# Row maxima of two query tiles in one VectorE instruction over a two-bank PSUM tensor

**Profiler page.** One profiled execution on the slowest core, in us unless ns is written; L12 is line 12 of the kernel. 1 busy time (PEld: TensorE's weight loads), 2 busy tenths in 40 slices (PEclk: granted clock), 3 DMA queues, 4 the chain that ended last, 5 costly groups with the idle time before them and its releaser, 6 DMA issues.

```text
span 563.8 us, 10988 instructions
## 1 busy us (share of the span) xinstructions
PE 533.5 (95%) x2761; PEld 442.2 (78%) x2761; DVE 473.5 (84%) x830; ACT 411.0 (73%) x745; POOL 95.5 (17%) x114
## 2 busy tenths in 40 slices
PE   3649999999999999999999999999999999999996
PEld 3438788887998888888888888888888888888884
DVE  6745899997655999999999999999999999999983
ACT  2734788884213888888888888888888888888885
POOL 6330787001211845000000020000000110000000
PEclk9676999999999999999999999999999999999999
DMA  5796866563555566555555565555555655555600
GB/s 149 188 234 165 186 170 164 123 149 92 151 140 147 161 162 155 126 123 121 122 122 128 130 167 130 130 125 123 121 124 121 164 124 122 124 130 130 147 22 19
DMA packets 63861, 76.59 MB, mean 136 GB/s; under 512 B 8896, under 2 KB 36576, under 8 KB 63840
## 3 DMA queue, kind: packets, MB, share of 16 engines
q1 hardware_dynamic: 62176, 72.14, 54.3%
q0 software_dynamic: 1664, 4.20, 2.3%
HBM read 11.29 MB, written 4.72 MB: 28 GB/s over the span
## 4 chain that ended last, share of the span: by engine, by line
PE 91%; DVE 3%; DMA 3%; SPq 1%; issue 1%; ACT 1%; ACTq 0%
PE M L1014 10%; PE OUT L1042 10%; PE SC L1027 10%; PE OUT L1041 10%; PE SC L1028 10%; PE OUT L1043 10%; PE OUT L1071 10%; PE OUT L1102 3%; PE OUT L1103 3%; PE OUT L1104 3%; PE OUT L1168 2%; PE M L1168 2%; DMA w_cur<-W 2%; PE M L1087 1%; DMA qk_raw<-in_L_attn_K 1%; PE SC L1157 1%
## 5 line engine op out<-in xcount | busy, mean ns | idle before, releaser
L823 DVE TENSOR_REDUCE negmax<-M 128x1 fp32r<-128x512 f32 x256 | 170.2, 685 | 33.7 <-PE M L1014 30.1
L668 ACT ACTIVATE probs<-SC 128x1024 f32<-128x1024 f32 x128 | 133.2, 1041 | 73.2 <-PE SC L1028 73.2
L832 DVE TENSOR_TENSOR p_lo<-probs,p_hi 128x1024 fp32r<-128x1024 f32 x128 | 155.3, 1213 | 2.0 <-ACT p_hi L677 1.9
L677 ACT ACTIVATE p_hi<-SC 128x1024 fp32r<-128x1024 f32 x128 | 133.9, 1046 | 0.0
L1014 PE MATMUL M<-k_hl,q_hh 128*128 128x512 f32 x256 | 98.9, 428 | 5.1 <-DMA k_hl<-lo_made 3.8
L1027 PE MATMUL SC<-q_hh,k_hl 128*128 128x512 f32 x256 | 101.5, 397 | 0.2 <-issue 0.2
L1028 PE MATMUL SC<-q_ml,k_1h 128*128 128x512 f32 x256 | 101.0, 395 | 0.0
L1042 PE MATMUL OUT<-p_hi,xa_cur 128*128 128x512 f32 x252 | 99.9, 396 | 0.0
L1041 PE MATMUL OUT<-p_hi,xa_cur 128*128 128x512 f32 x252 | 99.5, 395 | 0.0
L1043 PE MATMUL OUT<-p_lo,xa_cur 128*128 128x512 f32 x252 | 99.3, 394 | 0.0
L661 ACT ACTIVATE y_sb<-OUT,rden 128x128 f32<-128x128 f32 x256 | 80.3, 374 | 2.7 <-DVE rden L839 2.6
(11 more groups left out here) (168 smaller groups left out, 564.6 us busy)
## 6 DMA issues: line engine op xcount, KB each, us to landing
q_hh<-hi_made SPq DMA_DIRECT2D x124, 128.0 KB, 2.3
k_hl<-hi_made SPq DMA_DIRECT2D x62, 128.0 KB, 2.3
k_hl<-lo_made SPq DMA_DIRECT2D x62, 128.0 KB, 2.4
q_ml<-lo_made SPq DMA_DIRECT2D x62, 128.0 KB, 2.4
k_1h<-hi_made SPq DMA_DIRECT2D x62, 128.0 KB, 2.4
w_cur<-W SPq DMA_DIRECT2D x60, 128.0 KB, 2.0
w_cur<-in_L_ffn_w SPq DMA_DIRECT2D x16, 256.0 KB, 3.0
xa_cur<-xa POOLq DMA_DIRECT2D x8, 256.0 KB, 2.6
```

Source lines behind the costliest of these rows:

```text
L668: act.activation(probs[half][:, :], SC[half][:, :], ACT.Exp, scale=SCALE)
L677: act.activation(p_hi[s.par][:, half * 2:half * 2 + 2, :].rearrange("p n t -> p (n t)"), SC[half][:, :], ACT.Exp, scale=SCALE).then_inc(p_ ...
L823: dve.tensor_reduce(negmax[s1.par][:, j % 2, j // 2 * 32:j // 2 * 32 + 1], M[j % 2][:, :], AX.X, ALU.max, negate=True).then_inc(max_ok, 1)
L832: dve.tensor_tensor(lo, probs[half][:, :], hi.bitcast(fp32), ALU.subtract).then_inc(p_lo_ok, 1)
```

**Old kernel.**

- time, median of 3 runs: 565.08 us (563.15 to 565.64)
- span of the profiled execution: 563.8 us
- mean granted TensorE clock: 0.973
- TensorE matmul busy: 533.5 us (95%)
- TensorE weight load busy: 442.2 us (78%)
- VectorE busy: 473.5 us (84%)
- ScalarE busy: 411.0 us (73%)
- VectorE maxima reductions, 256: 170.2 us, 685 ns each

**Computes.**

```python
xq = jnp.einsum('btd,hrd->bthr', x, Q)
xk = jnp.einsum('bud,hrd->buhr', x, K)
scores = jnp.einsum('bthr,buhr->bthu', xq, xk) / sqrt(dim)
attn = jax.nn.softmax(scores, axis=3)
return jnp.einsum('bthu,bud,hde->bte', attn, x, VO)
...
x = L0_attn_x
xn = _layernorm(x, axis=-1)
x = x + _L0_attn_ref(xn, ...) + _L0_ffn_ref(xn, ...)
```

**Patch.** The two banks M become one tensor MM of two banks, and M[0] and M[1] are its halves. On TensorE the maxima products are issued in two pairs: the first pair where it stood, the second pair where the third product stood, ahead of the scores of the second half. A pair signals once, after its second product. VectorE reduces a pair with one instruction over 128x1024, and signals once. The second pair waits for the reduction of the first pair, and the first product of the first pair now waits for the shift copies of the previous head. Counts of the semaphore max_ok are adapted in two more places.

```diff
@@ -141,7 +141,8 @@
 
 
         SC = [bank("SC0", 2), bank("SC1", 2)]
-        M = [bank("M0"), bank("M1")]
+        MM = bank("M", 2)
+        M = [MM[:, 0:512], MM[:, 512:1024]]
         OUT = [bank("OUT0"), bank("OUT1")]
         SCbank = [SC[n // 2][:, (n % 2) * 512:(n % 2) * 512 + 512] for n in range(4)]
         WT = [OUT[1], OUT[0], M[0], M[1]]
@@ -813,15 +814,16 @@
                 s = Step(quad, k)
                 s2, s1, a4 = Step(quad, k - 2), Step(quad, k + 1), Step(quad, k + 4)
 
-                def maxima(tiles):
-                    for j in tiles:
-                        dve.wait_ge(m_made, s1.n * NT + j + 1)
-                        if j == 0 and not s1.at_least(2):
-                            dve.wait_ge(pad_ok, 10)
-                        elif j == 0:
-                            dve.wait_ge(shift_made, s1.n - 1)
-                        dve.tensor_reduce(negmax[s1.par][:, j % 2, j // 2 * 32:j // 2 * 32 + 1], M[j % 2][:, :], AX.X, ALU.max,
-                                          negate=True).then_inc(max_ok, 1)
+                def maxima(pair):
+
+                    dve.wait_ge(m_made, s1.n * 2 + pair + 1)
+                    if pair == 0 and not s1.at_least(2):
+                        dve.wait_ge(pad_ok, 10)
+                    elif pair == 0:
+                        dve.wait_ge(shift_made, s1.n - 1)
+                    dve.tensor_reduce(negmax[s1.par][:, :, pair * 32:pair * 32 + 1].rearrange("p i o -> p (i o)"),
+                                      MM[:, :].rearrange("p (i t) -> p i t", i=2), AX.X, ALU.max,
+                                      negate=True).then_inc(max_ok, 1)
 
                 def low_part(half):
                     dve.wait_ge(p_hi_ok, s.n * 2 + half + 1)
@@ -840,12 +842,12 @@
                                    OUT[j][:, 0:2 * (D + 1)].rearrange("p (n e) -> p n e", n=2)[:, :, D:D + 1]).then_inc(rden_ok, 1)
 
                 if s1.real():
-                    maxima(range(0, 2))
+                    maxima(0)
                 if s2.real():
                     reciprocals(0)
                     reciprocals(1)
                 if s1.real():
-                    maxima(range(2, NT))
+                    maxima(1)
                 if s.real():
                     low_part(0)
                 if s1.real():
@@ -995,24 +997,23 @@
                 s2, before, s1 = Step(quad, k - 2), Step(quad, k - 1), Step(quad, k + 1)
                 a3, a4 = Step(quad, k + 3), Step(quad, k + 4)
 
-                def maxima(tiles):
-
-                    for j in tiles:
-                        if j == 0:
-                            pe.wait_ge(q_hh_in[s1.slot], (s1.quad + 1) * 32)
-                            pe.wait_ge(k_hl_in[s1.slot], (s1.quad + 1) * 32)
-                            if s.real():
-                                pe.wait_ge(max_ok, s.n * NT + NT - 1)
-                            else:
-                                pe.wait_ge(w_ok, 4)
-                        elif j == 1:
-                            if s1.at_least(1):
-                                pe.wait_ge(shift_ok, s1.n)
-                                pe.wait_ge(shift_rest_ok, s1.n)
+                def maxima(pair):
+                    if pair == 0:
+                        pe.wait_ge(q_hh_in[s1.slot], (s1.quad + 1) * 32)
+                        pe.wait_ge(k_hl_in[s1.slot], (s1.quad + 1) * 32)
+                        if s.real():
+                            pe.wait_ge(max_ok, s.n * 2 + 2)
                         else:
-                            pe.wait_ge(max_ok, s1.n * NT + j - 1)
-                        pe.matmul(M[j % 2][:, :], q_hh[s1.slot][:, j * P:(j + 1) * P], k_hl[s1.slot][:, :],
-                                  start=True, stop=True).then_inc(m_made, 1)
+                            pe.wait_ge(w_ok, 4)
+                        if s1.at_least(1):
+                            pe.wait_ge(shift_ok, s1.n)
+                            pe.wait_ge(shift_rest_ok, s1.n)
+                    else:
+                        pe.wait_ge(max_ok, s1.n * 2 + 1)
+                    for i in range(2):
+                        j = pair * 2 + i
+                        last = pe.matmul(M[i], q_hh[s1.slot][:, j * P:(j + 1) * P], k_hl[s1.slot][:, :], start=True, stop=True)
+                    last.then_inc(m_made, 1)
 
                 def scores(half):
 
@@ -1073,16 +1074,14 @@
                         if n % 2 == 1:
                             last.then_inc(y_made, 1)
                 if s1.real():
-                    maxima(range(2, 3))
+                    maxima(1)
                 if s.real():
                     scores(1)
-                if s1.real():
-                    maxima(range(3, NT))
                 if before.real() and s.real():
                     values(0)
                 if s1.real():
 
-                    pe.wait_ge(max_ok, s1.n * NT + NT)
+                    pe.wait_ge(max_ok, s1.n * 2 + 2)
                     for i in range(2):
                         last = pe.matmul(M[1][0:33, i * P:(i + 1) * P], negmax[s1.par][:, i, :], ident_r[:, :], start=True, stop=True)
                     last.then_inc(shift_made, 1)
@@ -1137,7 +1136,7 @@
                     last.then_inc(place_made, 1)
                 elif part == "experts":
                     before_experts = 4 * EXPERTS_AT
-                    pe.wait_ge(max_ok, NT * (before_experts + 1))
+                    pe.wait_ge(max_ok, 2 * (before_experts + 1))
 
                     def transpose_rows(e, q):
                         if not (isinstance(e, int) and e < 2):
```

**Forecast.** TensorE was taken to bound the kernel, with nothing saved there; a stall of about 0.07 us a step over 62 steps added 4.3 us, hence 569.4 us, range 564.3 to 577 us.

**Effect.** New time over old: 1.0103, so slower.

| | before | after |
|---|---|---|
| time, median of the runs taken together | 565.35 us (563.15 to 565.64) | 570.0 us (568.88 to 572.84) |
| ratio | 1 | 1.0103 (95% interval 1.007 to 1.0136) |
| span of the profiled execution | 563.8 us | 567.0 us |
| VectorE busy | 473.5 us | 472.1 us |
| maxima reductions | 256 of 685 ns | 128 of 1221 ns |

What follows compares the result with a forecast made beforehand.

Steps and rivals of the forecast that it cites:

- TensorE sets the end and nothing is saved on it: TensorE's timeline, without a gap at 7.31 us a head's step: no product is removed, so 0 us saved.
- The joint reduction takes 1.2 us and saves hardly 0.1 us a pair: VectorE: one reduction over 128x1024 estimated at 1.2 us, against 1.28 us for two in a row.
- With VectorE unmoved the third product would be 0.21 us late: TensorE's third maxima product: waiting for both reductions, released at 317.75 instead of starting at 317.54, 0.21 us late.
- The 0.1 us that the forecast estimated for weight load and pipeline: TensorE at the third product: an estimated 0.1 us of weight load and pipeline exposed by the wait, added to 0.02-0.07 us.
- Part comes back: VectorE reaches the low parts up to 0.3 us earlier; ScalarE's high part lets only 0.14 to 0.19 us count.
- The next step's stall is smaller, so 0.07 us a step is left: A TensorE stall doesn't delay ScalarE's chain begun ahead, so about 0.07 us a step remains, 4.3 us over 62 steps.
- The earlier place of the fourth product costs nothing: TensorE: the fourth product delays the second half's scores by 0.23 us, unseen by ScalarE, busy until then; no cost.
- The first pair's new wait for the shift copies is free: TensorE's first maxima pair: the shift copies end well before 315.34, so waiting for them costs nothing.
- The way to a time no slower: Earlier VectorE chain closes the lateness, shorter VectorE work speeds the start: near 564.5 us; chances 0.07 faster, 0.33 same.
- the main term: TensorE's stalls at the third maxima product: about 0.07 us a step over 62 steps, 4.3 us.

**Why the prediction came out right, and the step of it that was missing.**

The kernel became 1.0% slower, 565.35 to 570.0 us, where 569.4 us had been forecast. **The main cause is the joint release.** The third maxima product used to need only the first tile's reduction; now it needs both, and the pair is reduced about 0.1 us too late in every second step. Two kernels with the fourth product in its new place and the same two GpSimd instructions cut took 565.68 us with single reductions and signals, and 570.74 us with joint ones. They differ besides only in the first pair's wait for the shift copies, which is shown below to cost nothing.

- *TensorE sets the end and nothing is saved on it.* Right. VectorE's busy time fell a little (473.5 to 472.1 us) while the time rose.
- *The joint reduction takes 1.2 us and saves hardly 0.1 us a pair.* Right: 1221 ns against 1.28 us for two in a row.
- *With VectorE unmoved the third product would be 0.21 us late.* The mechanism was right, and its full size is a little larger. With the wait alone added to the old order, nearly every step became 7.67 us instead of 7.32, and the time 585.97 us. Two single reductions take 1.28 us, and TensorE starts 0.05 us behind them, which gives 0.33 us, near the 0.32 us by which it came late (1.13 us behind the first output projection instead of 0.81); for the joint one, 0.21 and 0.06 us give 0.27 us. The 0.1 us that the forecast estimated for weight load and pipeline is this 0.05 to 0.06 us, plus about 0.02 us in the product pair behind it.
- *Part comes back, and ScalarE's second high part (the rounded exponentials of the second half) limits how much.* Right, and shown from both sides. The third product comes 0.11 us late, not 0.27 us, so 0.16 us came back, where 0.14 to 0.19 us had been forecast. In the trace the second low part (VectorE's subtraction of the high part) starts 0.03 to 0.04 us after the high part ends. With VectorE's addition to the accumulator cut from 0.67 to 0.14 us the stalls stayed (574.89 us, most of the surplus from meetings with GpSimd); with two ScalarE instructions a half merged into one, they vanished and the kernel took 565.8 us (ratio 1.0024) with the joint reduction still in it.
- *The next step's stall is smaller, so 0.07 us a step is left.* Right: steps of about 7.46 us in turn with 7.32 us, a mean of 7.395 against 7.318 us, 0.077 us more. The turns are not fixed: with two GpSimd instructions cut in the changed kernel they drew together to 7.37 to 7.42 us in nearly every step, with the same mean of 7.395 us.
- *The earlier place of the fourth product costs nothing.* This is the step that failed, though little hung on it. That place alone made the kernel 0.53% slower (567.83 against 564.5 us), with all regular steps at 7.30 to 7.34 us: the half that said that ScalarE doesn't see the later scores held. What the forecast had no term for is the meetings with GpSimd. VectorE, earlier now, waits a moment for ScalarE between its addition and its second low part. In that gap a GpSimd subtraction that stands ready gets its turn, and the low part takes 2.16 or 2.25 us instead of 1.2; TensorE pays with a step of 8.3 to 8.4 us. With two GpSimd instructions cut too, the kernel with only the place changed took 565.68 us, 0.22% over before, and had no long step. In the changed kernel the two long steps are worth 1.09 + 0.41 = 1.5 us in the trace; with the same two instructions cut there they went as well, but the median, 570.74 us, was not lower than 570.0 us, so that price is read from the trace alone. The remaining 0.2% of the place alone isn't settled.
- *The first pair's new wait for the shift copies is free.* Right: the changed kernel's undisturbed step takes 7.32 us, and with two ScalarE instructions a half merged into one nearly all its steps do, with this wait in each.
- *The way to a time no slower: the earlier chain closes the lateness, and the start gets faster.* It did not happen by itself; it took a ScalarE chain about 0.3 us shorter to close the lateness. That the change speeds the start is not shown: the first output projection comes at 57.26 to 60.45 us in the four profiles with it, and at 58.65 to 60.66 us in the four without.

The mechanism of the main term was right: 4.3 us had been forecast for the stalls, and the trace has 3.7 us in 25 steps and some 0.3 us in the last ones. That the sum came within 0.6 us of the median is in part luck. The meetings with GpSimd, 1.5 us in the trace, were missing, and with them the forecast would have been about 571 us, still within its range; and the interval of the ratio, 1.007 to 1.0136, alone spans nearly 4 us.

The Trainium skill, "SBUF — State Buffer", section "SBUF: two separate sides", says that a VectorE operation with two inputs in SBUF (the on-chip memory) and a GpSimd operation that reads SBUF take a shared port pair in turn, and that the one that comes second is blocked for the whole instruction of the other. The traces agree: the slow low part ended 1.08 us after GpSimd's subtraction, nearly the 1.2 us that it takes alone, and in the kernel before it was GpSimd's subtraction that took 2.47 us instead of 1.3.

**What to carry to other kernels.**

Fusing two instructions of an engine that does not set the end also fuses their signals: before counting the time saved, look up which product waits on the first of the two alone, and how much margin it has. Where the late wait is set by a third engine's chain, cutting that chain is worth more than cutting the engine named as releaser. And an engine that gets ahead and then waits leaves gaps, in which a neighbour that shares its way to memory can go first.

**What the runs showed of the hardware.**

- Two-input instructions of VectorE and GpSimd over SBUF don't share time here, they take turns. A low part of 1.2 us became 2.16, 2.25 and, beside a GpSimd subtraction of 3.50 us, 4.09 us. In the two cases of 2.16 and 2.25 us a VectorE gap of 0.07 to 0.08 us decided who waited; with no gap GpSimd did.
- TensorE's third product starts 0.05 to 0.06 us after the end of the reduction that it waits for. The weight load in front of it adds little: the slot of the product pair was 0.54 to 0.56 us without a stall and 0.56 to 0.59 us behind one.
- A stall that is set by a chain begun ahead of it is paid once in two steps: 0.15 us in every second step and none in the other in the changed kernel, about half of it in each with two GpSimd instructions cut.
- Behind pauses of TensorE of 1.96 and 0.42 us the granted clock from 70 to 73 us was 0.50 (the changed kernel with VectorE's addition cut), and matmuls took 0.63 us instead of 0.39; behind the changed kernel's own pause of 0.42 us, in front of the third product at 95.92, it stayed at 1.00.
- The first output projection comes at 57.26 us in the profile after and at 59.55 us before; in the other profiles it lies between 58.1 and 60.7 us, with no clear relation to what was changed. It goes with the granted TensorE clock from 40 to 60 us, the third number from the end of these rows (before, then after), as a share of the full 2.4 GHz; a mean between 0.5 and 1 is a stretch spent partly at 1.2 GHz. At 0.60 and 0.61 it came at 60.66 and 60.45 us, at 0.77 at 57.26 and 58.09 us:

```profile
40.00:60.00 20.00, 19.00 (x91) 15.94 (x90) 10.50 (x21) 7.73 (x11) 4.11 (x13) 0.69 0.62 155
```

```profile
40.00:60.00 20.00, 18.66 (x96) 15.61 (x96) 11.79 (x22) 9.24 (x14) 4.68 (x18) 0.77 0.64 159
```

The profiled spans (563.8 and 567.0 us) therefore differ by less than the steps alone: from the first output projection to the end the changed kernel is 5.5 us longer.
